# Edge list of a graph layer: compacted by one-hot matmuls on chip instead of by scatters to DRAM

### What is the reference?

```python
x = x + gnn(layernorm(x), W, b, gamma, beta, [src, dst])
#   deg = segment_sum(1, dst);  norm = rsqrt(deg)[src] * rsqrt(deg)[dst]
#   three times:
#     h   = x @ W[l].T
#     agg = segment_sum(h[src] * norm, dst) + b[l]
#     x   = relu(gamma[l] * batchnorm(agg) + beta[l])
x = x + lstm(layernorm(x), W_f, b_f, W_i, b_i, W_c, b_c, W_o, b_o)
```

### What was edited?

The scatters, the four lists in DRAM and their joining are gone. Places are split into a low part of 7 bits and a high part counted from the group's base. In the degree loop VectorE also builds a one-hot of the low part, and TensorE adds, with 16 more small matmuls a group, the edges' sources and destinations (as two 7-bit parts each, laid out by the high part over nine columns) to two PSUM banks at a column that is read from a table. The one-hots have their 8 edge tiles innermost and all operands in bf16; the product with `self_edge` goes from ScalarE to VectorE. The list, its windows and the all-reduce are finished in `graph_tables`. In `graph_layers` GpSimd copies the sources and the destinations of all node tiles once into static tables and subtracts the node base in one operation; `build` then has one VectorE operation, and the load of `first_edge_tile` stands only in the branch for extra edge tiles, in `build` and in `fetch`. The loops of `inputs` are no longer split. The diff, cut:

```diff
-def scatter(nc, pool, t, edge_lists, first, last, passed):
-
-    for j in range(first, last):
-        k = j % LISTS
-        if j >= LISTS:
-            hold(pool, t.scattered[k], 16 * (j // LISTS), passed)
-        nc.gpsimd.indirect_dma_start(
-            out=edge_lists[k][:, :], out_offset=bass.IndirectOffsetOnAxis(ap=t.place[:, j:j + 1], axis=0),
-            in_=t.pairs[:, j * 2:j * 2 + 2], in_offset=None,
-        ).then_inc(t.scattered[k], 16)
...
-            pool.wait_ge(t.blanked, 16 * LISTS)
-            pool.wait_ge(listable, 1)
-            scatter(nc, pool, t, edge_lists, 0, EARLY_SCATTERS, passed)
...
+            nc.vector.tensor_copy(iota_low[:, :, :], t.iota[:, :].unsqueeze(2).to_broadcast([P, P, 8]))
+            nc.vector.tensor_copy(iota_high[:, :, :], t.iota[:, 1:TILES + 1].unsqueeze(2).to_broadcast([P, TILES, 8]))
...
-            with dve.Fori(0, EDGE_TILES // 16) as i:
+            start, within = (place_ps[:, k * EDGE_TILES:(k + 1) * EDGE_TILES] for k in range(2))
+            step(nc.vector.tensor_copy(start_int[:, :], start.rearrange("p (g j) -> p g j", j=8)[:, :, 0]))
+            step(nc.vector.tensor_scalar(base_int[:, :], start_int[:, :], 7, None, ALU.arith_shift_right))
+            nc.vector.tensor_scalar(base_col[:, :], base_int[:, :], 1, None, ALU.arith_shift_left).then_inc(valued, 1)
+            step(nc.vector.tensor_copy(base_f[:, :], base_int[:, :]))
+            step(nc.vector.scalar_tensor_tensor(
+                place_f[:, :].rearrange("p (g j) -> p g j", j=8), base_f[:, :].unsqueeze(2).to_broadcast([P, GROUPS, 8]),
+                -float(P), start.rearrange("p (g j) -> p g j", j=8), ALU.mult, ALU.add))
+            step(nc.vector.tensor_tensor(place_int[:, :], place_f[:, :], within, ALU.add))
+            nc.vector.tensor_scalar(part_int[:, 0, 0, :], place_int[:, :], 127, None, ALU.bitwise_and)
+            step(nc.vector.tensor_scalar(part_int[:, 0, 1, :], place_int[:, :], 7, None, ALU.arith_shift_right))
+            nc.vector.tensor_copy(place_low[:, :], part_int[:, 0, 0, :])
+            step(nc.vector.tensor_copy(place_f[:, :], part_int[:, 0, 1, :]))
+            step(nc.vector.scalar_tensor_tensor(place_high[:, :], place_f[:, :], 1.0, kept[:, :], ALU.add, ALU.mult))
+            for b in range(SPAN):
+                last = nc.vector.scalar_tensor_tensor(
+                    values[:, b, :, :, :].rearrange("p h v e -> p (h v) e"),
+                    place_high[:, :].unsqueeze(1).to_broadcast([P, 4, EDGE_TILES]), float(b + 1),
+                    parts[:, :, :, :].rearrange("p h v e -> p (h v) e"), ALU.is_equal, ALU.mult)
+            last.then_inc(valued, 1)
+
+            with dve.Fori(0, GROUPS // 2) as i:
                 for half in range(2):
                     first = i * 16 + half * 8
+                    done = i * 8 + half * 4
                     dve.wait_ge(counted, i * 2 + half + 1)
                     nc.vector.tensor_tensor(
-                        low_hot[:, half, :, :], t.iota[:, :].unsqueeze(1).to_broadcast([P, 8, P]),
-                        dst_low[:, bass.ds(first, 8)].unsqueeze(2).to_broadcast([P, 8, P]), ALU.is_equal).then_inc(hot, 1)
+                        high_hot[:, half, 0, :, :], iota_high[:, :, :],
+                        parts[:, 0, 1, bass.ds(first, 8)].unsqueeze(1).to_broadcast([P, TILES, 8]), ALU.is_equal
+                    ).then_inc(hot, 1)
                     nc.vector.tensor_tensor(
-                        high_hot[:, half, :, 0, :], iota_n[:, :].unsqueeze(1).to_broadcast([P, 8, TILES]),
-                        dst_high[:, bass.ds(first, 8)].unsqueeze(2).to_broadcast([P, 8, TILES]), ALU.is_equal).then_inc(hot, 1)
-
-            dve.wait_ge(counted, EDGE_TILES // 8 + 3)
+                        place_hot[:, half, :, :], iota_low[:, :, :],
+                        place_low[:, bass.ds(first, 8)].unsqueeze(1).to_broadcast([P, P, 8]), ALU.is_equal
+                    ).then_inc(hot, 1)
+                    nc.vector.tensor_tensor(
+                        low_hot[:, half, :, :], iota_low[:, :, :],
+                        parts[:, 0, 0, bass.ds(first, 8)].unsqueeze(1).to_broadcast([P, P, 8]), ALU.is_equal
+                    ).then_inc(hot, 1)
+                    dve.wait_ge(hot, done + 1)
+                    nc.vector.tensor_tensor(
+                        high_hot[:, half, 1, :, :], high_hot[:, half, 0, :, :],
+                        self_edge[:, bass.ds(first, 8)].unsqueeze(1).to_broadcast([P, TILES, 8]), ALU.mult
+                    ).then_inc(hot, 1)
+
+            dve.wait_ge(counted, GROUPS + 3)
             nc.vector.tensor_scalar(loops[:, :], degree_ps[:, TILES:2 * TILES], 1.0, None, ALU.add)
             nc.vector.tensor_scalar(degree[:, :], degree_ps[:, 0:TILES], 1.0, None, ALU.add).then_inc(deg, 1)
+            src_list, dst_list = (list_ps[k][:, 0:2 * EDGE_TILES].rearrange("p (e v) -> p e v", v=2) for k in range(2))
+            step(nc.vector.tensor_copy(t.dst_f[:, :], dst_list[:, :, 0]))
+            step(nc.vector.scalar_tensor_tensor(dst_1[:, :], dst_list[:, :, 1], float(P), t.dst_f[:, :], ALU.mult, ALU.add))
+            nc.vector.tensor_scalar(t.dst_f[:, :], dst_1[:, :], float(P), None, ALU.subtract).then_inc(list_ready, 1)
+            step(nc.vector.tensor_copy(place_f[:, :], src_list[:, :, 0]))
+            nc.vector.scalar_tensor_tensor(t.src_i[:, :], src_list[:, :, 1], float(P), place_f[:, :], ALU.mult, ALU.add)
...
-            act.wait_ge(selves, 1)
-            with act.Fori(0, EDGE_TILES // 16) as i:
-                for half in range(2):
-                    first = i * 16 + half * 8
-                    act.wait_ge(hot, i * 4 + half * 2 + 2)
-                    for k in range(8):
-                        last = nc.scalar.activation(high_hot[:, half, k, 1, :], high_hot[:, half, k, 0, :], ACT.Copy,
-                                                    scale=self_edge[:, bass.ds(first + k, 1)])
-                    last.then_inc(self_hot, 1)
...
+            pe.wait_ge(valued, 2)
+            with pe.Fori(0, GROUPS // 2) as i:
                 for half in range(2):
-                    pe.wait_ge(hot, i * 4 + half * 2 + 2)
-                    pe.wait_ge(self_hot, i * 2 + half + 1)
+                    column = nc.tensor.value_load(base_col[0:1, bass.ds(i * 2 + half, 1)], min_val=0,
+                                                  max_val=2 * LAST_EDGE_TILE)
+                    pe.wait_ge(hot, i * 8 + half * 4 + 2)
                     for k in range(8):
-                        last = nc.tensor.matmul(degree_ps[:, :], low_hot[:, half, k, :],
-                                                high_hot[:, half, k, :, :].rearrange("p s n -> p (s n)"),
-                                                start=False, stop=False)
+                        for h in (0, 1):
+                            nc.tensor.matmul(list_ps[1 - h][:, bass.ds(column, 2 * SPAN)]
+                                             .rearrange("p (b v) -> p b v", v=2), place_hot[:, half, :, k],
+                                             values[:, :, h, :, bass.ds(i * 16 + half * 8 + k, 1)]
+                                             .rearrange("p b v e -> p b (v e)"),
+                                             start=False, stop=False, skip_group_check=True)
+                    pe.wait_ge(hot, i * 8 + half * 4 + 4)
...
-            rows_ahead(0, SORTED_AT - 1)
-            sp.wait_ge(listed_ready, LISTS)
-            for k in range(LISTS):
-                sp.wait_ge(t.scattered[k], 16 * len(range(k, LAST_EDGE_TILE + 1, LISTS)))
-                for g, blocks in ((0, P), (1, EDGE_TILES - P)):
-                    sp.dma_start(partial[k][0:blocks, g * 2 * P:(g + 1) * 2 * P],
-                                 edge_lists[k][g * P * P:(g * P + blocks) * P, :]
-                                 .rearrange("(b e) v -> b (e v)", e=P)).then_inc(listed_loaded, 16)
-            rows_ahead(SORTED_AT - 1, QUADS - 1)
+            rows_ahead(0, QUADS - 1)
...
-            for k in range(LISTS):
-                nc.gpsimd.memset(partial[k], -1.0).then_inc(listed_ready, 1)
-            scatter(nc, pool, t, edge_lists, EARLY_SCATTERS, LAST_EDGE_TILE + 1, passed)
-            pool.wait_ge(list_tables, 4)
-            nc.gpsimd.partition_all_reduce(reduced, candidates, P, bass.bass_isa.ReduceOp.max).then_inc(list_reduced, 1)
-            pool.wait_ge(list_tables, 6)
             with pool.Fori(0, USED) as n:
                 first = nc.gpsimd.value_load(t.first_edge_tile[0:1, bass.ds(n, 1)], min_val=0, max_val=LAST_EDGE_TILE)
                 nc.gpsimd.tensor_copy(sources[:, bass.ds(n, 1), :].rearrange("p a s -> p (a s)"),
                                       t.src_i[:, bass.ds(first, WINDOW)]).then_inc(source_ready, 1)
-            pool.wait_ge(source_ready, USED)
+                nc.gpsimd.tensor_copy(dst_here[:, bass.ds(n, 1), :].rearrange("p a s -> p (a s)"),
```

(126 more changed lines are left out.)

207 lines of the change are left out of this document (80 added, 127 removed).

### What does the profiler show before the change?

The page is one execution under the profiler, slowest core; times in us unless marked ns, Lnnn a source line. Parts: engine busy times, 40 slices in busy tenths (PEclk is TensorE's granted clock), DMA queues, the critical chain, the costliest instruction groups (busy, mean ns, idle before and its releaser), DMA issues.

```text
span 4335.9 us, 70589 instructions
## 1 busy us (share of the span) xinstructions
PE 3864.3 (89%) x16607; PEld 2916.2 (67%) x16608; DVE 2589.7 (60%) x6347; ACT 1772.0 (41%) x3990; POOL 875.1 (20%) x938
## 2 busy tenths in 40 slices
PE   3668777897779988679999999999999999999997
PEld 2546533684348733458888888888888788888885
DVE  4335466555665467667777765545554566666665
ACT  5334411552126422745555543333333344444443
POOL 5440266004630066020000000000000111111111
PEclk9889899999999999789999999999999999999998
DMA  1554366225642266553333321221221344444442
GB/s 28 85 88 127 122 182 173 75 92 149 174 121 92 100 189 179 203 175 118 118 118 118 116 102 70 84 84 73 79 84 65 107 133 143 131 142 133 142 133 92
DMA packets 195795, 513.83 MB, mean 119 GB/s; under 512 B 31284, under 2 KB 40976, under 8 KB 175488
## 3 DMA queue, kind: packets, MB, share of 16 engines
q1 hardware_dynamic: 150448, 380.98, 26.7%
q0 software_dynamic: 45264, 132.06, 10.9%
HBM read 305.25 MB, written 207.68 MB: 118 GB/s over the span
## 4 chain that ended last, share of the span: by engine, by line
PE 56%; DVE 1%; issue 0%; POOL 0%; DMA 0%; ACT 0%; SPq 0%; POOLq 0%; DVEq 0%; ACTq 0%
PE cell_ps L1728 23%; PE gate_ps L1707 20%; PE cell_ps L1735 10%; PE x_turn_ps L1696 1%; PE turn_all_ps L1719 1%; PE gate_ps L1714 0%; PE x_turn_ps L1714 0%; PE turn_all_ps L1714 0%; DMA zin<-w_c_in 0%; PE cell_ps L1807 0%; POOL before L1173 0%; DMA ce_gnn<-table 0%; DVE state_weights_low L1422 0%; ACT state_weights_high L1594 0%; POOL gates L1173 0%
## 5 line engine op out<-in xcount | busy, mean ns | idle before, releaser
L1728 PE MATMUL cell_ps<-state_weights_high,h_high 128*128 128x512 f32 x2528 | 914.5, 402 | 7.9 <-DVE state_weights_low L1422 6.2
L1728 PE MATMUL cell_ps<-state_weights_low,h_high 128*128 128x512 f32 x1856 | 726.9, 392 | 0.0
L1735 PE MATMUL cell_ps<-state_weights_high,h_low 128*128 128x512 f32 x1856 | 662.1, 391 | 0.0
L1614 ACT ACTIVATE gates<-before 128x384 f32<-128x384 f32 x632 | 332.4, 526 | 755.3 <-DVE before L1456 743.2
L1728 PEld LDWEIGHTS cell_ps<-state_weights_high,h_high 128*128 128x128 f32 x2528 | 477.2, 189 | 124.8 <-issue 7.0
L1707 PE MATMUL gate_ps<-x_weights_high,ce_x_high 128*128 128x512 f32 x1264 | 514.9, 407 | 11.6 <-DVE x_weights_low L1422 11.6
L1707 PE MATMUL gate_ps<-x_weights_low,ce_x_high 128*128 128x512 f32 x1264 | 500.2, 396 | 0.0
L1707 PE MATMUL gate_ps<-x_weights_high,ce_x_low 128*128 128x512 f32 x1264 | 499.3, 395 | 0.0
L481 POOL DMA_INDIRECT gathered<-table,sources x360 | 347.6, 966 | 685.0 <-issue 637.9
L926 PE MATMUL sum_ps<-gathered,choose 128*128 128x512 f32 x720 | 364.4, 628 | 104.5 <-DVE choose L564 82.9
L912 PE MATMUL z_ps<-gnn_weights_high,gnn_high 128*128 128x512 f32 x948 | 393.3, 415 | 21.7 <-DVE gnn_low L547 21.4
(11 more groups left out here) (225 smaller groups left out, 6077.2 us busy)
## 6 DMA issues: line engine op xcount, KB each, us to landing
table<-stage SPq DMA_DIRECT2D x316, 256.0 KB, 2.0
gate_in<-zin SPq DMA_DIRECT2D x79, 1024.0 KB, 3.9
inputs<-gate_in SPq DMA_DIRECT2D x79, 1024.0 KB, 4.9
ce_gnn<-table SPq DMA_DIRECT2D x79, 256.0 KB, 2.9
residual<-ce_gnn SPq DMA_DIRECT2D x79, 256.0 KB, 3.9
res<-residual SPq DMA_DIRECT2D x79, 256.0 KB, 2.7
rows_in<-x_in SPq DMA_DIRECT2D x78, 256.0 KB, 4.8
ce_x<-x_in SPq DMA_DIRECT2D x79, 224.0 KB
```

Of the source, the lines that this page charges most:

```text
L1614: nc.scalar.activation(gates[:, j, 0:3, :], before[:, j, 0:3, :], ACT.Sigmoid).then_inc(gates_ready, 1)
L1728: last = nc.tensor.matmul(cell_ps[j][:, :], h_high[:, kt, :], weights[:, kt, j, :, :].rearrange("p g u -> p (g u)"), start=(kt == 0 and pa ...
L1735: return nc.tensor.matmul(cell_ps[j][:, :], h_low[:, kt, :], weights_high[:, kt, j, :, :].rearrange("p g u -> p (g u)"), start=False, stop ...
```

### How fast was the old version?

| what | value |
|---|---|
| median of 3 runs | 4325.3 us (4320.02 to 4330.93) |
| the profiled execution | 4337.65 us, span 4335.9 us |
| granted TensorE clock, mean | 0.968 |
| TensorE busy | 3864.3 us (89%) |
| VectorE busy | 2589.7 us (60%) |
| ScalarE busy | 1772.0 us (41%) |
| GpSimd busy | 875.1 us (20%) |
| DMA, mean | 119 GB/s |

### What did the forecast say?

TensorE was taken to set the end, with the graph part ahead of gates and cells. A front about 65 us shorter (75 + 15 - 25) and 90 us from the edge tiles gave 155 us less: 4170 us, range 4100 to 4240.

### Did it help?

Change in run time: -3.8%.

The changed kernel takes 4160.05 us (median of 4 runs, 4159.52 to 4160.89), against 4325.27 us before. The ratio is 0.9618, with a 95% interval from 0.9601 to 0.9635: 165 us less. The profiled executions have spans of 4335.9 and 4157.5 us, 178.4 us apart: the one before took 4337.65 us, 12 us over its median.

A forecast was written before the change was run, and what follows sets the result against it.

The forecast's parts named there:

- The rows of the first stage: TensorE's row tiles while GpSimd scatters: 6.0 us a tile falls to 4.0, about 37 tiles, some 75 us less.
- the joining of the lists: List work between the row tiles of the first stage, which goes too: guessed at 15 us less.
- The table stage: Stage ahead of the row tiles: loop kept at 3.5 us a group, 25 us added for splitting, joining and reduction.
- The loop over the 20 groups: Table stage: ScalarE's pacing goes, VectorE builds four one-hots a group, TensorE gets 16 more matmuls; 3.5 us a group, as before.
- the 25 us for the work outside the loop: Table stage: 25 us added for splitting the values, joining the list and the reduction.
- The edge tile: Edge stages: subtraction and one of two register loads go; 3.06 us a tile less 0.38, times 237 tiles, 90 us.
- VectorE's own 0.6 us: Edge stages: gain a tile if VectorE alone counted; taken as 0.38 us because of TensorE's and GpSimd's work.
- The strongest way to the other side: Table and edge stages: non-overlapping small matmuls add 92 us, an unimproved edge tile 76 us: 4338 us; slower given 0.02.
- Its first half: Table stage: 24 strided small matmuls a group don't overlap, 338 ns each, 8.1 us a group, 92 us more.
- Its second half: Edge stages: VectorE's path keeps the edge tile at 3.0 us, 76 us more than forecast.

### Why was the prediction right?

The forecast was 4170 us and the kernel takes 4160. The main cause of the 165 us is double, and each half was put back by itself. With 125 scatters added again, to buffers that nothing reads, the kernel took 4240.85 us, 81 us more. With the old build of the one-hot, which loads two registers and subtracts before it compares, it took 4260.35 us, 100 us more. With both put back, and a register load in GpSimd's fetch, it took 4354.03 us, against 4332.47 us of the kernel before beside it.

**The rows of the first stage, forecast at 75 us for the scatters and 15 us guessed for the joining of the lists: right.** Between the first load of rows and the first gather lie 344.8 us instead of 434.9, 90.1 less. The scatters put back cost 78.8 of them, so about 11 are left for the joining, which no run put back. That the sum meets the forecast to 0.1 us is luck, as the profiled execution before was 12 us slower than the median. The forecast took the rate of a stretch without scatters (4.0 us a tile) for the stretch with them (6.0 us), and this came out: 837 TensorE instructions from 100 to 320 us instead of 582. The loads of rows land in 2.7 us (median) instead of 4.8. In the kernel with the scatters put back, the DMA engines were busy for 36% of the time and moved 123 GB/s ahead of the scatters, and were busy for 51% and moved 90 GB/s with them; a load of rows landed in 2.6 and in 5.7 us. "DMAs initiated by the scalar, sync or gpsimd engine will ultimately run on the same 16 DMA engines", says the Trainium skill (DMA: Bandwidth & Descriptors, Issuing engines are not separate DMA queues). The run agrees in that the scatters of GpSimd's queue slow the loads of SyncE's: VectorE waited 123.4 us in 36 waits for loads of rows. But the scatters' own packets take 1.4% of the engines' time; it is the packets of the loads and stores that get longer, from 86 to 162 ns in the mean. Why they do is open.

**The table stage, forecast at 25 us more: the sign was right, the size too large.** It took 12.0 us more. The loop over the 20 groups was forecast to keep its length, at 3.5 us a group, and did: 3.3 us a group, 64.2 us from the start of its first degree matmul to that of its last, against 65.3 before. The term that was mis-sized is the 25 us for the work outside the loop: with the splitting of the values ahead of it the first degree matmul starts 5.4 us later, and the joining of the list and the reduction behind the loop take 7.7 us more, together 13. That the loop stayed where it was is partly luck: ScalarE no longer paces it and VectorE's four one-hots need 0.49 + 0.69 + 0.69 + 0.49 = 2.36 us, but TensorE's 24 matmuls with their weight loads take 3.3 us. A comparison of 1024 elements takes 686 ns with all operands in bf16, where it took 1225 ns with float32 inputs. The Trainium skill gives `tensor_tensor` in bf16 twice the rate of float32 (VectorE: DVE Perf Modes, The perf-mode tier table; 1224 against 2293 ns for 2048 elements); the trace agrees, with 1.8 for this size.

**The edge tile, forecast at 3.06 less 0.38 us, 90 us over three layers: right, and a little more.** From 460 to 640 us the tile takes 2.5 us. The gathers of the three layers take 88 us less, and with the products between them 96.2 us less. VectorE's path to the one-hot was named as the limit, and the old build by itself brings the 3.05 us back. The forecast counted the loads of registers as the larger part of that path (57.2 us of idle time against 17.5 us of subtraction in 71 tiles). With the two loads put back ahead of the comparison, but no subtraction, the kernel took 4200.49 us, 40 us more, and the subtraction with its semaphore added another 60. That doesn't speak against the forecast: by the estimate from the waits, the loads cost VectorE about 0.5 us a tile and the subtraction 0.2, but some of the loads' time is hidden while something else holds the tile at 2.5 us. The forecast capped the gain below VectorE's own 0.6 us because TensorE is busy for 2.43 us a tile, and took GpSimd at 1.98 us of busy time with gaps between. It is the gaps that it left unsized: two gathers now start in 2.5 us, 0.95 us of work and 0.30 us of gap each. The load that left GpSimd's fetch was worth 3 us at most (4162.97 us with it put back).

**The sum.** Forecast were 90 + 90 - 25 = 155 us. The traces have 90.1 + 96.2 - 12.0 us and 4.1 us at the end, 178.4 in all, and the medians 165. So that the forecast came within 10 us of the result says no more than that: the 25 us of the table stage alone missed by 13, and no stretch is known better than the 12 us by which the profiled execution before was slower than the median.

**The strongest way to the other side, 4338 us, didn't come.** Its first half had the small matmuls stand one behind the other, 8.1 us a group. The recorded length of one doesn't say how often one starts: the row that the 338 ns came from has 144 such matmuls in 22.4 us of busy time, so they overlapped already. In the changed kernel 24 of them take 3.3 us. Its second half had VectorE's path stay at 3.0 us; by the estimate it is 2.3 us without the subtraction and the loads ahead of the comparison.

### What carries over to other kernels?

Look in the kernel's own trace for a stretch in which the suspected traffic is missing: here its rate (4.0 us a tile) was what the rest had once the traffic was gone. Many small indirect writes can cost the loads beside them more than their bytes say: here 81 us for 125 writes of 1 KB. In a loop paced by one engine, count what that engine does ahead of the result that another waits for, register loads and waits on its own semaphore too; the same register load on an engine with a gap cost 3 us at most. What each part is worth when it is put back alone depends on the next limit, which can hide some of it. And when a limit goes, look for the next: here the spacing of the gathers points at GpSimd, with 1.25 us a gather.

### What was not expected of the hardware?

- **A gather starts every 1.25 us on GpSimd, with a register load ahead of it or without.** 0.95 us of work and 0.30 us of gap; a register load put in once a tile cost 3 us at most over 237 tiles. That GpSimd is the limit of the edge tile now is read from this spacing and the tile's 2.5 us. No run took gathers away, so it is argued and not shown.
- **Small transfers that fill 1.4% of the DMA engines' time nearly double that of the packets beside them.** With 125 scatters of 1 KB put back, a packet of SyncE's queue took 162 ns in the mean instead of 86, and a load of 256 KB landed in 5.7 us instead of 2.6. Why is open.
- **Eight matmuls of 160 bf16 columns take 2.49 us where the moving operand has a stride of 16 bytes, and 1.28 us where it is in one piece.** The Trainium skill has lines of 16 bytes in SBUF and a penalty for each access that goes to a new line (SBUF — State Buffer, Door 1: The DMA port swizzle), and the trace agrees. Yet with that operand in one piece the loop kept its length, as the 16 small matmuls beside them went from 0.06 to 0.125 us apart. A start every 0.13 us is also what the kernel before shows, with neither operand strided (eight in 1.25 us). What sets this pace is open.
- **The granted clock fell where TensorE waited for rows.** In the changed kernel with scatters added, TensorE was granted 0.98 from 120 to 180 us, busy for 52.8 of 60 us, and 0.86 from 197 to 400 us, busy for 137.5 of 203 us with waits for the rows between. Without the scatters it was granted 1.00, the upper level, over the same stretch, busy for 173.9 of 203 us.
